# Three output-projection tiles of a decoder kernel, each one slot later

**Profiler page.** One profiled execution on the slowest core, in us unless ns is written; L12 is line 12 of the kernel. 1 busy time (PEld: TensorE's weight loads), 2 busy tenths in 40 slices (PEclk: granted clock), 3 DMA queues, 4 the chain that ended last, 5 costly groups with the idle time before them and its releaser, 6 DMA issues.

```text
span 1591.2 us, 29760 instructions
## 1 busy us (share of the span) xinstructions
PE 1557.6 (98%) x11196; PEld 1119.6 (70%) x11196; DVE 1188.9 (75%) x1849; ACT 1115.9 (70%) x1450; POOL 711.0 (45%) x634
## 2 busy tenths in 40 slices
PE   9999999999999999999999999998999999999996
PEld 7756766676676677667667766764677887878884
DVE  5687577668767766875776687898887777777876
ACT  5797778778677777876877787688356665666664
POOL 5133124203402410440241044463488888897885
PEclk9999999999999999999999999999999999999998
DMA  5101102201200220220022022001712222222211
GB/s 177 54 27 42 40 1 81 80 1 53 93 17 1 81 80 2 74 86 2 2 80 80 1 81 80 28 28 54 196 34 86 87 80 75 84 86 76 71 41 67
DMA packets 49224, 95.77 MB, mean 60 GB/s; under 512 B 3600, under 2 KB 3920, under 8 KB 49104
## 3 DMA queue, kind: packets, MB, share of 16 engines
q1 hardware_dynamic: 39680, 75.89, 15.5%
q10 hardware_dynamic: 9424, 18.09, 3.0%
HBM read 60.38 MB, written 33.59 MB: 59 GB/s over the span
## 4 chain that ended last, share of the span: by engine, by line
PE 87%; DVE 6%; ACT 4%; issue 1%; POOL 1%; DMA 1%; ACTq 0%; SPq 0%; POOLq 0%; DVEq 0%
PE bank L570 15%; PE bank L571 13%; PE bank L572 13%; PE phases L1280 7%; PE kv_sum L672 7%; PE phases L1281 7%; PE kv_sum L646 7%; PE phases L1285 7%; PE phases L580 4%; PE phases L587 3%; DVE feat L846 2%; PE phases L1339 2%; PE phases L1305 2%; DVE feat L853 1%; PE phases L1319 1%
## 5 line engine op out<-in xcount | busy, mean ns | idle before, releaser
L846 DVE SCALAR_TENSOR_TENSOR feat<-feat,phases 128x1024 f32<-128x1024 f32 x256 | 300.9, 1216 | 175.5 <-ACT feat L736 175.5
L736 ACT ACTIVATE feat<-phases 128x1024 f32<-128x1024 f32 x256 | 248.2, 1023 | 109.2 <-PE phases L580 95.6
L743 ACT ACTIVATE feat<-feat 128x1024 f32<-128x1024 f32 x256 | 266.7, 1059 | 29.8 <-DVE feat L846 25.3
L749 ACT ACTIVATE feat<-feat 128x1024 f32<-128x1024 f32 x256 | 258.4, 1050 | 39.3 <-DVE feat L853 39.2
L430 POOL TENSOR_TENSOR xt_hi<-xt_raw,singles 128x512 fp32r<-128x512 f32 x60 | 67.4, 1154 | 474.7 <-PE bank L572 454.0
L853 DVE TENSOR_SCALAR feat<-feat 128x1024 int32<-128x1024 int32 x256 | 198.5, 805 | 15.0 <-ACT feat L743 14.7
L452 POOL TENSOR_TENSOR res<-res,bo_all 128x512 f32<-128x512 f32 x60 | 72.0, 1224 | 185.8 <-DMA res<-x 185.5
L672 PE MATMUL kv_sum<-feat,kv_cols 128*32 128x512 f32 x1024 | 124.1, 602 | 0.0
L646 PE MATMUL kv_sum<-feat,v 128*32 128x256 f32 x2048 | 123.8, 382 | 0.0
L1395 ACT ACTIVATE xs<-xs,shift,rstd 128x512 f32<-128x512 f32 x96 | 71.5, 807 | 63.5 <-POOL shift L1218 63.4
L570 PE MATMUL bank<-xt_hi,wq_hi 128*128 128x512 f32 x256 | 107.1, 418 | 0.0
(11 more groups left out here) (225 smaller groups left out, 3654.4 us busy)
## 6 DMA issues: line engine op xcount, KB each, us to landing
normed<-res SPq DMA_DIRECT2D x32, 513.0 KB, 4.5
xt_raw<-xT SPq DMA_DIRECT2D x15, 1024.0 KB, 6.4
res<-x SPq DMA_DIRECT2D x30, 512.0 KB, 4.4
xs<-normed SPq DMA_DIRECT2D x24, 513.0 KB, 3.8
out<-xs ACTq DMA_DIRECT2D x24, 512.0 KB, 2.8
feat<-normed SPq DMA_DIRECT2D x8, 513.0 KB, 3.8
out<-feat ACTq DMA_DIRECT2D x8, 512.0 KB, 2.8
xt_raw<-ctx SPq DMA_DIRECT2D x8, 256.0 KB, 3.6
```

The source lines that it names most:

```text
L736: act.activation(feat[2 * (w % 2) + p][:, 0, :], phases[:, 2 * p:2 * p + 2, :].rearrange("p h n -> p (h n)"), ACT.Identity, bias=ROUND).th ...
L743: act.activation(f[:, 1, :], f[:, 0, :], ACT.Sin, scale=-TWO_PI).then_inc(sin_done, 1)
L749: act.activation(f[:, 0, :], f[:, 0, :], ACT.Sin, scale=-TWO_PI, bias=HALF_PI).then_inc(feat_ready, 1)
L846: dve.scalar_tensor_tensor(f[:, 0, :], f[:, 0, :], ROUND, phases[:, 2 * p:2 * p + 2, :].rearrange("p h n -> p (h n)"), ALU.subtract, ALU.s ...
```

**Starting point.**

- median of 3 runs: 1590.66 us (1590.04 to 1592.17)
- the profiled execution: its own time: 1592.97 us
- its span in the profile: 1591.2 us
- TensorE (PE) busy: 1557.6 us, 98%
- weight loads (PEld): 1119.6 us, 70%
- VectorE (DVE) busy: 1188.9 us, 75%
- ScalarE (ACT) busy: 1115.9 us, 70%
- GpSimd (POOL) busy: 711.0 us, 45%
- mean granted TensorE clock: 0.995 of full
- chain that ended last: PE 87%, DVE 6%, ACT 4%

**Reference program.**

```python
q = x @ Wq.T + bq;  k = x @ Wk.T + bk;  v = x @ Wv.T + bv      # 16 heads of 32
p = einsum('blhd,dm->blhm', q_or_k, proj_mat) / sqrt(32)         # m = 128
q_prime, k_prime = concat([cos(p), sin(p)]) / sqrt(128)
kv  = einsum('blhm,blhd->bhmd', k_prime, v)
out = einsum('blhm,bhmd->blhd', q_prime, kv)
x = layernorm(x + out @ Wo.T + bo)
...                                                              # second part: a context lookup and a
                                                                 # quantised 512 x 512 layer, two more layernorms
```

**Patch.** In the steady order `W(1, 0)`, `W(1, 1)` and `W(1, 2)` move from slots 5, 6 and 7 to slots 6, 7 and 8. In slot 8 the tile stands ahead of `turned(0)`, the transposes of the first half of the key-value sums. `W(1, 3)` stays in slot 9. The lists of batch 0's own start and of the ending are not edited, and batch 0 leaves these steps out.

```diff
-        5: [K(1, 3), sin(5), cos(5), W(1, 0), kv(4)],
-        6: [Q(0, 0), sin(6), cos(6), W(1, 1), kv(5)],
-        7: [Q(0, 1), sin(7), cos(7), save(0), W(1, 2), kv(6)],
-        8: [Q(0, 2), sin(8), cos(8), turned(0), kv(7), save(1)],
+        5: [K(1, 3), sin(5), cos(5), kv(4)],
+        6: [Q(0, 0), sin(6), cos(6), W(1, 0), kv(5)],
+        7: [Q(0, 1), sin(7), cos(7), save(0), W(1, 1), kv(6)],
+        8: [Q(0, 2), sin(8), cos(8), W(1, 2), turned(0), kv(7), save(1)],
```

**Effect.** Change in run time: +0.15%.

The changed kernel takes 1593.29 us (median of 22 runs, 1591.25 to 1595.48), the kernel before 1590.47 us (22 runs, 1589.30 to 1594.03). The ratio is 1.0015, with a 95% interval of 1.0009 to 1.0021: 1590.47 x 0.0015 = 2.4 us slower, with 1.4 to 3.3 us as its bounds (the two medians lie 2.8 us apart). That is within 0.2%, as was likeliest by the prediction, but the time lies 0.7 us above its range (1589.3 to 1592.6).

The account below looks back on a forecast made before the run. TensorE was taken to bound the first part, never waiting in steady repetitions. Moving products cost 0 there and about 0 us in the last repetition (+1.5 - 0.3 - 1.1), giving 1590.8 us, range 1589.3 to 1592.6 us.

Parts of the forecast that it names:

- The six ordinary repetitions: Steady repetitions: slot 5 about 2.9 us shorter, slot 8 as much longer, no wait opens; price 0.
- a new wait of 1.3 to 1.6 us: Last repetition, second moved tile: TensorE arrives about 2.9 us sooner, its bank is free only 1.3 us sooner.
- the old waits of 0.3 and 1.2 us: Last repetition: TensorE's existing waits, used up as the new wait pushes TensorE back.
- the bank it needs is free only 1.3 us sooner: Last repetition, second moved tile: VectorE is rid of one tile, which costs it 1.32 us.
- the sum of the prediction: Last repetition: new wait less the old waits used up, +1.5 - 0.3 - 1.1, about 0 us in all.
- The product: One moved product on TensorE, read from slot 8 of the steady order: about 2.9 us.
- The rival of the prediction: Short slot 5, late ScalarE: 0.8 us wait in each of seven repetitions, 1598 us; slower by over 0.2% had chance 0.05.
- The likeliest class: Whole kernel: time within 0.2% of the kernel before, chance 0.92.

Follow-up runs that it names:

- the light one: Changed kernel with VectorE's quantisation steps in slots 4 to 7 of the seventh repetition on 8 columns in place of 512; 1589.44 us, ratio 0.9982 to the kernel before.

**Why the prediction was wrong.**

**What was predicted and what came.** No change in all (1590.8 us, 1589.3 to 1592.6 us) was predicted; the changed kernel took 1593.29 us, 2.4 us more than the kernel before by the ratio (1.0015). The three products were moved between slots 5 to 8 of a repetition's 16 slots. Slots 5 to 10, where the change can act, are timed in each trace from the first phases of slot 5 to those of slot 11.

**The six ordinary repetitions: right.** It was predicted that moving three products of TensorE's work between slots costs nothing as long as no wait opens. Slots 5 to 10 take 46.75 us before and after, without one wait.

**The seventh repetition: right place, one term mis-sized.** There VectorE also quantises the last weight, and the prediction foresaw a new wait of 1.3 to 1.6 us at the second moved tile, in slot 7, given back by the old waits of 0.3 and 1.2 us. The wait stood at that tile, but was 2.8 us. The step that failed is "the bank it needs is free only 1.3 us sooner": it came 0.2 us sooner. VectorE reached slot 6 sooner by the 1.3 us of one tile, but ran into a GpSimd subtraction that it had missed by 0.03 us in the kernel before, and the two absolute values that it computes there took 2.36 us in place of 1.28. Slots 5 to 10 went from 48.76 to 49.80 us.

**The main cause is shown for these slots: VectorE's two absolute values met GpSimd's subtraction, and the bank that TensorE needed came free 1.1 us later than forecast.** With that one GpSimd operation cut to 8 columns the pair took 1.28 us, the wait 1.7 us and the slots 48.77 us; the whole kernel took 1591.04 us against 1591.25 us for the kernel before beside it (ratio 1.0001, 0.9991 to 1.0011). The same cut in the order before left its slots at 48.75 us, and its time at a ratio of 0.9993 (0.9984 to 1.0003). With VectorE's quantisation on 8 columns the changed order had no wait at all and 46.75 us, as in the other repetitions. So the loss needs both, a full VectorE and the meeting with GpSimd. Section 1 (Specifications) of the Trainium skill's "GPSIMD Engine Reference" says that GpSimd shares its SBUF interfaces with VectorE and contends with VectorE's instructions in a two-port mode or with two SBUF inputs. The trace agrees that the two engines contend, with 2.36 against 1.28 us for VectorE's pair and 1.82 against 1.30 us for GpSimd's operation; the pair has one SBUF input, and no run here shows in which mode it ran.

**The rest of the sum.** With the collision gone the sum of the prediction came true, in part because errors in it cancel. The product is 2.7 us (slot 5 went from 8.67 to 5.95 us), not 2.9, and the bank that was already 0.3 us late before the change was not counted into the new wait: 0.3 + 2.7 - 1.3 = 1.7 us. A wait also cost the slots more than its length, which the prediction left out on both sides. Above the 46.75 us without waits, the one of 1.7 us cost 2.02 us, the one of 2.75 us 3.05, and the two old ones of together 1.5 us cost 2.01, some 0.3 us more for each.

**The rest of the 2.4 us: a term that was left out, and settled only in part.** The slots explain 1.04 us. TensorE's granted clock can fall behind a wait to half, the lower of its two levels, 1.2 for 2.4 GHz, and the prediction had no term for that. In a second trace of the changed kernel the clock fell about 1.5 us after the 2.75 us wait ended, and the slots took 51.34 us, 1.5 us more. In the first trace it did not fall there, but near 1160 us, which cost 1.5 us as well. With the eviction put ahead of the quantisation in the changed order, a 2.0 us wait was followed by a fall too. In the five traces whose waits in these slots were shorter, 1.8 us at most (the kernel before, both with the GpSimd operation cut, the order before with the eviction first, and the light one), the clock stayed full there. The length of the wait alone does not decide it: a wait of 2.4 us before 1160 us stands in all eight traces, and the clock was half there in four of them, two of each order. Falls that begin between 1100 and 1105 us occur in both orders too (in the kernel before from 1103.2 us, behind a wait of 2.03 us).

How often the clock falls in the timed runs shows only in their mean granted clock, which is on record to three places for each. Its average is 0.9947 for the 22 runs of the changed kernel, and 0.9953 and 0.9950 for the 21 and 19 runs of the kernel before that were timed beside the experiments. Over 1590 us, 0.0003 to 0.0006 of the clock is 0.5 to 1.0 us (an estimate, and across batches of runs). So the clock plausibly makes up a good part of the remaining 1.4 us, but it is not shown that it makes up all of it, nor that all of it hangs on the new wait. Two smaller differences of the two traces, 0.2 us between slot 11 and the end of the first part and 0.4 us in a wait for a load of the second part, were not tested.

**The rival of the prediction** was a wait of 0.8 us in each of the seven repetitions behind a late ScalarE, 1598 us in all. It did not appear.

**The range.** Its upper end of 1592.6 us had no room for an added wait in the seventh repetition, although the sum there (+1.5 - 0.3 - 1.1) was a difference of estimates near 1 us each. The likeliest class, within 0.2%, was right.

**What to carry to other kernels.**

Where an engine is full, the time at which a freed buffer comes is not the old time less the work moved away: shifting its instructions by 1.3 us can bring them beside another engine's and cost nearly as much (here 1.08 us of 1.3). Before moving work, read GpSimd's timeline beside VectorE's operations that read and write SBUF, and treat a near miss (0.03 us) as a cost waiting to happen.

A repetition that carries extra work, here the last of seven, decides what a change to a shared order costs; the six free ones hide it. A new TensorE wait is to be priced with a possible fall of the clock behind it: of the three traces here with a wait of 2.0 to 2.75 us in the changed slots, two had one, and in the changed kernel it cost some 1.5 us more.

**What the runs showed of the hardware that was not expected.**

VectorE's pair of 128x1024 absolute values, SBUF to SBUF, takes 1.28 us alone and took 2.36 to 2.55 us in slot 6 beside GpSimd's work; its phase step, which reads PSUM, takes 2.33 to 2.35 us either way. The loss is standing still and not a lower speed: of the pair that took 2.36 us in the changed kernel the first operation took its usual 0.68 us and the second 1.76 us, ending 0.55 us after GpSimd's subtraction, and with VectorE's rounding step cut to 8 columns it still took 1.29 us, as long as the GpSimd operation beside it. With the eviction ahead of the quantisation, VectorE's pairs met GpSimd's operations in full in three slots, and slots 5 to 10 of the order before took 3.4 us more (48.76 to 52.16 us).

TensorE's granted clock does not fall at a fixed distance from a wait. In the second trace of the changed kernel TensorE stood for 2.75 us, issued again at full clock from 1043.6 us, and ran at half from about 1045.1 to 1048.6 us. With the eviction first in the changed order the half clock began 0.3 us after TensorE resumed; in the order before with the eviction first it began at 1159.0 us, 0.9 us before TensorE resumed from a wait of 2.39 us, and lasted 6.5 us.
